# Inverting two groups' softmax sums a stage earlier, and moving the fetch, add and store of finished groups between expert steps

### What does this kernel compute?

```python
x = x + tanh(g_xattn[0]) * L0_xattn(layernorm(x), ctx, ...)   # 16 heads, softmax, Wo
x = x + tanh(g_ffn[0])   * L0_ffn(layernorm(x), ...)
x = x + tanh(g_xattn[1]) * L1_xattn(layernorm(x), ctx, ...)   # 8 heads, clip, softmax, layernorm, gelu
x = x + tanh(g_ffn[1])   * L1_ffn(layernorm(x), ...)          # router, top 2 of 8 experts
# L1_ffn:
logits = xf @ Wr + br
topk_logits, topk_idx = top_k(logits, 2); gates = softmax(topk_logits)
h = relu(einsum('td,edh->teh', xf, W1) + b1)                  # E=8, hidden 512
y = einsum('teh,eho->teo', h, W2) + b2
out = einsum('te,teo->to', dense_gates, y)
```

### What does the change do?

Part two gets a tail: SyncE, after its last store has been issued, loads the sums and numerators of groups 0 and 1, and VectorE takes two reciprocals, still inside part two's block. In part three the load of the numerators and the spread of the inverted sums begin at group 2; the reciprocal of all sums in short form (`recip`) becomes a stage of group 0. In the list, first-batch steps come every 54 units in place of 40, the eight row scatters of each batch's last group stand 4 units apart, and the batch's steps begin 60 units behind the last of them. Fetching the first batch's results is no longer in the list: a group is fetched at steps 1, 5, 9, 13 of the last batch, added four steps later, and stored three steps after that. For groups 4 to 7 all fetches are issued first, each on its own semaphore, then the adds, then the stores. Computation and amounts of expert work are the same.

```diff
@@ end of part two, SyncE and VectorE
                 run_steps(sp, step, ROUNDS - 1)
+                last = UNITS - NBLK
+                sp.wait_ge(o_moved[last % 2], 16 * (last // 2 + 1) + 16)
+                for dst, src in ((sums, runs[S0:2 * S0]), (O_all, runs[0:S0])):
+                    sp.dma_start(dst[:, 0:2, :].rearrange("p g (c t) -> p (g c) t", c=RUNS),
+                                 src[:, :, 0:2 * RUNS, :].rearrange("s h c t -> (s h) c t")).then_inc(first_loaded, 16)
...
                 run_steps(dve, step, count=count, per=4 * ROUND)
+                dve.wait_ge(first_loaded, 32)
+                for g in range(2):
+                    ins = dve.reciprocal(sums[:, g, :], sums[:, g, :])
+                count.step(ins)
@@ the list
-        PLAN = {"cst": 0, "crs": 63, "oT": 222, ...
+        PLAN = {"cst": 0, "recip": 62, "crs": 63, "oT": 222, ...
-        PERIOD, STEP_EVERY, PLAN_READY = 491, 40, 60
+        PERIOD, STEP_EVERY, PLAN_READY = 491, 54, 60
+        FIRST = {"oT": -10, "x1": 50, "x1s": 52, "x1r": 54, "cn": 60, "xn": 62, "recip": 64}
+        def begins(s, g):
+            at = FIRST.get(s, PLAN[s]) if g == 0 else PLAN[s]
+            if s[:4] == "rows" and ends_batch(g):
+                at = PLAN["rows0"] + 4 * int(s[4:])
+            return at + PERIOD * g
...
             for b in range(last):
-                at = PLAN["rows7"] + PERIOD * (FIRST_GROUP[b] + BATCHES[b] - 1) + PLAN_READY
+                at = begins("rows7", FIRST_GROUP[b] + BATCHES[b] - 1) + PLAN_READY
                 events += [(at + STEP_EVERY * n, len(PLAN), step, which) for n, which in enumerate(steps_of(b))]
-                events.append((at + STEP_EVERY * len(steps_of(b)), len(PLAN), fetch, (b,)))
...
             for b, k in steps_of(last):
                 step(b, k)
-                if k >= 6 and done:
-                    combine(done.pop(0))
-            fetch(last)
-            for g in done + list(range(FIRST_GROUP[last], GROUPS)):
-                combine(g)
+                for do, begin in ((fetch, 1), (combine, 5), (store, 8)):
+                    if k >= begin and (k - begin) % 4 == 0 and (k - begin) // 4 < done:
+                        do((k - begin) // 4)
+            for do in (fetch, combine, store):
+                for g in range(done, GROUPS):
+                    do(g)
@@ part three, SyncE
-                for dst, src in ((sums, runs[S0:2 * S0]), (O_all, runs[0:S0])):
-                    sp.dma_start(dst[:, 0, :]...).then_inc(R["first_loaded"], 16)
...
-                sp.dma_start(O_all[:, 1:GROUPS, :]...).then_inc(R["o_loaded"], 16)
+                sp.dma_start(O_all[:, 2:GROUPS, :]...).then_inc(R["o_loaded"], 16)
...
-                    sp.dma_start(sums[H0 * s:H0 * s + H0, 1:GROUPS, :], r_scratch[1:]...)
+                    sp.dma_start(sums[H0 * s:H0 * s + H0, 2:GROUPS, :], r_scratch[2:]...)
...
-                    for g in range(FIRST_GROUP[b], FIRST_GROUP[b] + BATCHES[b]):
-                        ... two loads from y_rows, then_inc(R["fetched"], 16)
-                        sp.wait_ge(R["fetched"], 32 * (g + 1))
+                    elif g < FIRST_GROUP[-1]:
+                        sp.wait_ge(signal, value - 32)
+                    ... two loads from y_rows, then_inc(signal, 16)
@@ part three, VectorE
-                dve.wait_ge(R["first_loaded"], 32)
-                count.step(dve.reciprocal(sums[:, 0, :], sums[:, 0, :]))
-                dve.wait_ge(R["all_loaded"], 16 * GROUPS)
-                dve.reciprocal(recip, recip).then_inc(R["recip"], 1)
+                    if s == "recip" and g == 0:
+                        dve.wait_ge(R["all_loaded"], 16 * GROUPS)
+                        dve.reciprocal(recip, recip).then_inc(R["recip"], 1)
                     if s == "oT":
-                        if g == 1:
+                        if g == 2:
                             dve.wait_ge(R["o_loaded"], 16)
                             dve.wait_ge(R["sums_loaded"], 16 + 16 * S0)
```

More of the change, by code:

```diff
@@ L659, in flamingo_kernel @@
         o_moved = [sem(f"o_moved{b}") for b in range(2)]
+        first_loaded = sem("first_loaded")
+        runs = os_scratch.rearrange("b j s h t -> s h (b j) t")
+        RUNS = GTOK * COLS // UTOK
         S_ps = [psum[:, 2 * b:2 * b + 2, :] for b in range(3)]
@@ L868, in flamingo_kernel @@
         R = {name: sem(name) for name in (
-            "first_loaded sums_loaded all_loaded recip o_loaded w2x_set "
+            "sums_loaded all_loaded recip o_loaded w2x_set "
             "oT y x1s x1r x1b xn cturn cT cst crs cn cnturn knT k k1 v v1 xturn xT pk ev cols up upm h g "
@@ L964, in flamingo_kernel @@
         bank = [psum[:, n, :] for n in range(8)]
-        PLAN = {"cst": 0, "crs": 63, "oT": 222, "cn": 270, "y": 315, "cnturn": 366, "knT": 402, "x1": 404,
+        PLAN = {"cst": 0, "recip": 62, "crs": 63, "oT": 222, "cn": 270, "y": 315, "cnturn": 366, "knT": 402, "x1": 404,
             "x1s": 434, "x1r": 464, "k": 513, "k1": 567, "cturn": 621, "xn": 701, "cT": 746, "xturn": 761,
@@ L1025, in steps_of, with ends_batch, in_order, fetch_done @@
             return [(b, k) for k in range(-3, N_TILES[b] + 1)]
-        def in_order(stage, step, fetch, combine):
+        def ends_batch(g):
+            return g + 1 == FIRST_GROUP[BATCH_OF[g]] + BATCHES[BATCH_OF[g]]
+        def begins(s, g):
[3 more added lines that the diff above has]
+            return at + PERIOD * g
+        def in_order(stage, step, fetch, combine, store):
             last = len(BATCHES) - 1
-            events = [(at + PERIOD * g, n, stage, (s, g, g % 2))
-                      for g in range(GROUPS) for n, (s, at) in enumerate(PLAN.items())]
+            events = [(begins(s, g), n, stage, (s, g, g % 2)) for g in range(GROUPS) for n, s in enumerate(PLAN)]
             for b in range(last):
-                at = PLAN["rows7"] + PERIOD * (FIRST_GROUP[b] + BATCHES[b] - 1) + PLAN_READY
+                at = begins("rows7", FIRST_GROUP[b] + BATCHES[b] - 1) + PLAN_READY
                 events += [(at + STEP_EVERY * n, len(PLAN), step, which) for n, which in enumerate(steps_of(b))]
-                events.append((at + STEP_EVERY * len(steps_of(b)), len(PLAN), fetch, (b,)))
             for _, _, do, which in sorted(events, key=lambda e: e[:2]):
                 do(*which)
-            done = list(range(FIRST_GROUP[last]))
+            done = FIRST_GROUP[last]
             for b, k in steps_of(last):
                 step(b, k)
-                if k >= 6 and done:
-                    combine(done.pop(0))
-            fetch(last)
-            for g in done + list(range(FIRST_GROUP[last], GROUPS)):
-                combine(g)
+                for do, begin in ((fetch, 1), (combine, 5), (store, 8)):
[4 more added lines that the diff above has]
+                    do(g)
+        def fetch_done(g):
+            n = g - FIRST_GROUP[-1]
+            if n < 0:
+                return R["fetched"], 32 * (g + 1)
+            tiles_on = len(range(n, sum(N_TILES), TILE_RING))
+            return tile_loaded[n], 16 * tiles_on + 32
         def nothing(*_):
@@ L1052, in _ @@
             def _(sp):
-                runs = os_scratch.rearrange("b j s h t -> s h (b j) t")
-                per = GTOK * COLS // UTOK
-                for dst, src in ((sums, runs[S0:2 * S0]), (O_all, runs[0:S0])):
-                    sp.dma_start(dst[:, 0, :].rearrange("p (c t) -> p c t", c=per),
-                                 src[:, :, 0:per, :].rearrange("s h c t -> (s h) c t")).then_inc(R["first_loaded"], 16)
+                per = RUNS
                 for g in range(GROUPS):
@@ L1061, in _ @@
                                  runs[S0, :, per * g:per * g + per, :]).then_inc(R["all_loaded"], 16)
-                sp.dma_start(O_all[:, 1:GROUPS, :].rearrange("p g (c t) -> p (g c) t", c=per),
-                             runs[0:S0, :, per:, :].rearrange("s h c t -> (s h) c t")).then_inc(R["o_loaded"], 16)
+                sp.dma_start(O_all[:, 2:GROUPS, :].rearrange("p g (c t) -> p (g c) t", c=per),
+                             runs[0:S0, :, 2 * per:, :].rearrange("s h c t -> (s h) c t")).then_inc(R["o_loaded"], 16)
                 sp.dma_start(RT[:, :], route).then_inc(R["routes_loaded"], 16)
-                sp.wait_ge(R["recip"], 1)
+                sp.wait_ge(R["recip"], 2)
                 sp.dma_start(r_scratch.rearrange("g h t -> (g h) t"), recip).then_inc(R["sums_loaded"], 16)
@@ L1068, in _ @@
                 for s in range(S0):
-                    sp.dma_start(sums[H0 * s:H0 * s + H0, 1:GROUPS, :], r_scratch[1:].rearrange("g h t -> h g t"))\
+                    sp.dma_start(sums[H0 * s:H0 * s + H0, 2:GROUPS, :], r_scratch[2:].rearrange("g h t -> h g t"))\
                       .then_inc(R["sums_loaded"], 16)
@@ L1104, in step, with fetch, store @@
                           .then_inc(w2_loaded[j % RING], 16)
[L1106 to L1110, removed]
+                def fetch(g):
```

(26 more changed lines are left out.)

### What did one profiled run look like?

How to read it: one execution, slowest core, us unless ns; L and a number is a source line. 1 busy time by engine, 2 the same in 40 slices (tenths; PEclk the granted TensorE clock), 3 DMA queues, 4 the chain that set the end, 5 groups by cost and what they waited for, 6 DMA issues and landing times. The chain is left out here.

```text
span 1050.7 us, 32530 instructions
## 1 busy us (share of the span) xinstructions
PE 820.4 (78%) x12147; PEld 669.8 (64%) x12147; DVE 656.9 (63%) x1988; ACT 432.7 (41%) x727; POOL 352.6 (34%) x471
## 2 busy tenths in 40 slices
PE   1874997988989899348998988988987777257990
PEld 1543886877868687235657766765887766256880
DVE  6782775766757577535688899988755434016223
ACT  2451453543535354303434553653434543023450
POOL 4652000000000000011112154444356787525771
PEclk9997999998999999659989998998778999679995
DMA  8688443543535443399999900000223544246664
GB/s 227 220 319 259 135 136 101 144 112 113 141 105 140 118 123 107 110 156 138 141 193 147 104 21 8 17 19 17 66 73 99 145 137 125 58 131 173 169 181 120
DMA packets 127168, 132.55 MB, mean 126 GB/s; under 512 B 14221, under 2 KB 98066, under 8 KB 126896
## 3 DMA queue, kind: packets, MB, share of 16 engines
q1 hardware_dynamic: 122480, 122.09, 50.6%
q0 software_dynamic: 4544, 8.44, 2.4%
HBM read 75.27 MB, written 56.10 MB: 125 GB/s over the span
## 5 line engine op out<-in xcount | busy, mean ns | idle before, releaser
L757 ACT ACTIVATE probs<-psum 128x1024 f32<-128x1024 f32 x64 | 129.2, 2018 | 96.8 <-PE psum L842 96.8
L1308 ACT ACTIVATE hE<-psum,w 128x128 f32<-128x128 f32 x312 | 89.2, 368 | 160.5 <-PE psum L1792 160.5
L817 PE MATMUL psum<-q_stack,window 128*128 128x16 bf16 x4096 | 132.3, 192 | 0.0
L817 PEld LDWEIGHTS psum<-q_stack,window 128*128 128x128 bf16 x4096 | 126.5, 100 | 0.1
L1776 PE MATMUL psum<-sums,hE 128*128 128x128 f32 x624 | 92.8, 295 | 22.6 <-DVE xe L1594 18.3
L1199 POOL DMA_INDIRECT y_rows<-y,y_at x78 | 79.6, 1020 | 85.5 <-DVE y L1584 69.2
L807 PEld LDWEIGHTS psum<-q_content,k_stack 128*128 128x128 bf16 x2048 | 81.4, 100 | 31.9 <-issue 10.7
L1776 PEld LDWEIGHTS psum<-sums,hE 128*128 128x128 f32 x624 | 80.8, 202 | 29.6 <-issue 18.3
L738 POOL COPY v_now<-V_all 128x128 f32 (+1 forms) x64 | 18.9, 297 | 239.2 <-PE psum L833 239.2
L1792 PE MATMUL psum<-xe,w 128*128 128x128 f32 x624 | 90.0, 291 | 11.1 <-POOL w L1209 5.8
L1584 DVE TENSOR_TENSOR y<-psum,w 128x128 f32<-128x128 f32 x78 | 22.7, 291 | 113.7 <-PE psum L1776 79.9
(11 more groups left out here) (246 smaller groups left out, 1603.6 us busy)
## 6 DMA issues: line engine op xcount, KB each, us to landing
sums<-w2e SPq DMA_DIRECT2D x78, 256.0 KB, 2.7
x_rows<-RT SPq DMA_DIRECT2D x2, 8256.0 KB, 73.7
k_stack<-k_scratch SPq DMA_DIRECT2D x64, 192.0 KB, 3.3
os_scratch<-o_sum SPq DMA_DIRECT2D x64, 128.0 KB, 3.8
k_scratch<-k_part SPq DMA_DIRECT2D x8, 768.0 KB, 4.5
q_stack<-q_scratch SPq DMA_DIRECT2D x64, 96.0 KB, 2.2
q_content<-q_scratch SPq DMA_DIRECT2D x64, 96.0 KB, 2.7
q_stack<-q_scratch SPq DMA_DIRECT2D x64, 95.9 KB, 2.3
```

The source lines that it names most:

```text
L757: act.activation(probs[(k + 1) % 2][:, :].rearrange("p (n i) -> p i n", n=BLK), S_ps[(k + 1) % 3].rearrange("p a (i n) -> p (a i) n", n=BL ...
L817: mm = pe.matmul(sv[:, i // 32, i % 32, :], wnd[:, SEQ - 1 - i:SEQ - 1 - i + KEYS], qi[:, i, :], start=False, stop=False, skip_group_check ...
L1308: ins = act.activation(hE[j % 2][:, c, :], hidden(b, j)[:, c * P:(c + 1) * P], ACT.Relu, bias=b1[:, c:c + 1])
```

### How fast was the old version?

| quantity | us |
|---|---|
| three timed runs, median | 1058.55 (1054.18 to 1059.49) |
| the profiled execution | 1052.53, span 1050.7 |
| TensorE busy | 820.4 (78% of the span) |
| VectorE busy | 656.9 (63%) |
| ScalarE busy | 432.7 (41%) |
| GpSimd busy | 352.6 (34%) |

### What was predicted before the run?

The kernel was taken as bound by chains of waits at three places and the engines' fixed order between them; gains 10 + 18 + 4 + 1 = 33 us gave about 1025 us, range 1013 to 1038.

### What happened to the run time?

The kernel now needs 2.7% less time.

The changed kernel takes 1030.02 us (median of 4 runs, 1024.61 to 1031.74) against 1057.74 for the kernel before in the same comparison, 27.7 us faster. The ratio, averaged over the rounds of the comparison, is 0.9733, 95% interval 0.9687 to 0.978.

The account below looks back on a forecast made before the run.

Parts of the forecast that it names:

- the largest term: Between the batches: TensorE's 27.6 us idle, with four serial fetches ahead of the last batch's row loads; 18 us gain claimed.
- The seam between the batches: Between the batches: rows ready when first-batch steps end, nothing fetched between; 18 us gained of TensorE's 27.6 us idle.
- the block of scatters: Between the batches: 6 us kept for first-batch steps stalled behind eight scatters on GpSimd, 1.27 us apart.
- the restart: Between the batches: 3 us of TensorE's 27.6 us idle kept as remaining for starting again.
- The head: Start of part three: group 1 gets its sums already inverted, its product comes at about 458 us, a gain of 10 us.
- the block boundary: Before part three: two reciprocals of 3.35 us stand ahead of it, putting it at about 445 us in place of 436.
- A third statement: Start of part three: the sums for group 2 should land near 477 us, long before they are needed.
- The tail: End of kernel: fetches issued together, adds become the chain, about 3.5 + 9.3 us instead of 15 + 2.3, gain 4.
- The last batch: Last batch's steps: spreading the first batch's adds gives perhaps 1 us, against heavier transfers beside the weight loads.
- The strongest objection of the forecast: Both batches: scatters and fetches stall 78 tiles over a microsecond each, more first-batch steps left behind; about 1064 us; slower 0.02.

### Why was the prediction right, and which step of it was wrong?

**The main cause.** The forecast was 1025 us, 33 us faster, within 1013 to 1038; the kernel took 1030.0, 27.7 us faster. The cause named as the largest term holds. Before, SyncE fetched four finished groups one after another, each pair of loads waiting for the one ahead, before it loaded the last batch's rows, and TensorE stood idle 27.6 us. With these fetches alone put back between the batches the changed kernel took 1043.1 us instead of 1030.0 and TensorE idled 21.1 us. That is 13 of the 28 us. At the seam itself the fetches cost 20.5 us (463.7 us from group 1's product to the last batch's first tile, 443.2 without them there), and the last batch was 4.6 us shorter in exchange.

**The seam between the batches: forecast 18 us, measured 19.3.** The gain is read in two stretches, from group 1's product to group 7's row positions and from there to the last batch's first tile (420.3 + 42.2 us before, 416.7 + 26.5 after). The moved fetches are the larger half: with them and the old list the two stretches took 450.9 us, 11.6 less than before, the time was 1032.8 us, and TensorE idled 13.0 us while GpSimd finished the row scatters. The new list adds 7.7 us to that in the traces (2.8 in the time, within the intervals), and it is worth nothing alone: with the new list and the old fetches the two stretches took 463.7 us, 462.5 before. The forecast kept 6 us for tiles stalled behind the block of scatters. Before, 5 results took 14.1 us behind group 7's positions; at that pace 7 would take 19.8, and they took 25.8, so the block cost 6.0. The forecast kept 3 us for the restart, and here too it was near: the last batch's first tile comes 0.35 us behind the last result of the first batch, but the time from this tile to its result grew from 5.4 to 8.1 us. Counted with these 2.7 us the seam gave 16.5. In this table of the changed kernel by stretches (length; busy us of TensorE, its weight loads, VectorE, ScalarE and GpSimd; granted clock; share of the DMA engines, GB/s) the price is seen:

```profile
880.00:882.00 2.00, 1.35 (x10) 1.17 (x11) 1.83 (x9) 1.03 (x4) 1.71 (x2) 1.00 0.68 191
882.00:884.00 2.00, 1.02 (x8) 0.83 (x8) 1.83 (x7) 0.94 (x4) 1.08 (x2) 1.00 0.30 79
884.00:886.00 2.00, 0.00 (x0) 0.00 (x0) 1.83 (x9) 0.29 (x2) 1.70 (x2) 0.79 0.43 160
886.00:888.00 2.00, 1.65 (x8) 1.68 (x9) 0.21 (x2) 0.00 (x0) 1.39 (x3) 0.50 0.16 52
```

VectorE is busy with the position and plan arithmetic, and TensorE, idle from 883.0 to 886.4, waits for its tile. From 886 to 902 us it was granted 0.50, which is 1.2 of 2.4 GHz, and eight matmuls of a tile took 2.04 us in place of 1.13.

**The head: forecast 10 us, measured 6.2 (6.0 in a second profile).** The head is the stretch from part two's last numerator to group 1's product, 33.9 us before and 27.8 after. The mechanism was right: before, the last of eight loads of the inverted sums was issued at 454.7, landed 12.9 us later, at 467.6, and group 1's product began at 467.7; this wait of 12.5 us is gone. The sizes were off in two terms. The work moved ahead of the block boundary delays part three by 13.2 us behind part two's last numerator, where about 11.2 had been put (445 us for the boundary against 433.8 for the last numerator): loading two groups' sums and numerators took 4.2 and 5.1 us from issue to landing, against 2.7 and 2.9 for one group. And the stages from the boundary to group 1's product took 14.6 us instead of 13, since the short-form reciprocal of 3.35 us comes late, behind a normalization that waits for GpSimd. A third statement failed outright: the sums for group 2 were to land near 477 us, long before they are needed. The last of the eight loads now went out at 469.1 and landed 11.0 us later, at 480.1; group 2's product began at 480.1, and VectorE had stood idle 4.6 us before it (4.0 to 5.3 in five other profiles with this head). So the wait was shortened and moved to group 2: at group 2's product the gain was 1.9 us, 43.1 us behind part two's end against 45.0. The other engines had work in that time (TensorE was busy for 4.2 of the 5 us from 475 to 480), and 2.5 to 5.0 us were still gained at group 7's positions, against a kernel with the old head alone. That kernel took 1034.8 us against 1029.8 beside it, with intervals that overlap.

**The tail: forecast 4 us, measured 4.7.** The serial fetches took 15 us. Issued together, each lands later (medians of 4.9 us for the first load of a pair and 5.1 for the second, instead of 3.0 and 3.3), but the first pair is there after 3.8 us and the adds follow without a pause. This rests on the two traces; no run put the serial fetches back. The Trainium skill ("DMA: Bandwidth & Descriptors", section "Anatomy of one DMA — SWDGE (gpsimd) path") gives a DMA that GpSimd issues about 2.0 us of fixed time plus its bytes over 436 GB/s. An estimate from that page, for a pair of 256 KB loads taken as one transfer, is 3.2 us. The loads here are issued by SyncE; the trace agrees with the rule roughly: 3.6 to 3.8 us from pair to pair while they are serial.

**The last batch: forecast 1 us gained, measured 6.0 lost (4.7 in a second profile).** This is the step that failed. From its first tile to its last result the batch took 102.8 us against 96.9 before. The forecast said that spreading the first batch's adds over the steps would gain a little against heavier transfers beside the weight loads. Of the 6.0 us, 2.7 lie ahead of the batch's first result and belong to the restart, as said; from the first result on it took 94.7 us against 91.5 before, a loss of 3.2 (1.2 to 3.4 in the three other profiles of a batch with the same instructions). So the sign is wrong, and the size is known to a few us only. With fetches, adds and stores all moved behind the batch this part took 82.6 us; with the fetches alone beside it 87.2, with the adds and stores alone 92.7, with both 94.7. The kernel before, four adds close together and no fetches, had 91.5. So the adds and stores cost 10.1 us spread and 8.9 dense, and the fetches up to 2.2 more: spreading gained nothing, and fetching beside the steps costs. The cost isn't at the weight loads, where the forecast looked for it: in the changed kernel's last batch TensorE waited for no load at all (before, 1.6 us for weights), and VectorE waited for results to land.

The adds also take longer beside the steps than alone, as this timeline of the changed kernel shows:

```profile
940.55 1.98 DVE L1633 SCALAR_TENSOR_TENSOR C<-C,wts,X 128x128 f32<-128x128 f32 x4
...
940.86 0.73 POOL L1242 COPY w<-W1E 128x644 f32 x1
...
942.57 1.14 DVE L1638 SCALAR_TENSOR_TENSOR C<-O_all,wts,C 128x128 f32<-128x128 f32 x4
```

Four instructions that take 1.14 us take 1.98 when GpSimd's copy of a tile's weights, 0.73 us, falls among them. Each of the four groups met this once (1.98 to 2.14 us for four); with all adds behind the batch, and no such copy, no one of the 64 instructions took over 0.353 us. The kernel before paid the same (1.71 to 2.24 us), so this is a part of what adds cost beside the steps, and not the loss against before. By the Trainium skill ("SBUF — State Buffer", section "Who interferes with whom") a VectorE instruction with two SBUF inputs contends with a GpSimd instruction that reads SBUF. The trace agrees.

What did grow is the wait for results to land. In the changed kernel's chain of waits (start us, us, what), GpSimd's scatters and weight copies follow each other tile after tile, and then a result's landing holds the chain:

```profile
983.17 0.59 issue
983.77 0.34 POOL w L1242
984.11 0.50 issue
984.61 0.21 POOLq L1241
984.82 4.80 DMA y_rows<-y,y_at
```

VectorE may overwrite a tile's row addresses only when the scatter that used that slot has landed. It waited 10.9 us for this in the last batch (5.3 to 9.2 in the three other profiles of the same instructions), against 2.0 before and 2.3 with nothing beside the steps. This one is at 985 us, long after the last fetch at 951, so the fetches are not the whole of it; why single landings take 4.8 us there stays open. The strongest objection of the forecast, that the scatters and fetches stall all 78 tiles by over 1 us each, did not come about: what was lost is the 6 us at the seam and these few us of the last batch.

**The sum.** Forecast 10 + 18 + 4 + 1 = 33. Measured in the traces: 6.2 + 19.3 + 4.7 - 6.0 = 24.2, and the timed difference of 27.7 is 3.5 more. The tail came out a little larger than forecast, the seam near it, the head smaller, the batch with the opposite sign.

### What carries over to other kernels?

Loads for the next phase should not stand in one queue behind reads that nobody needs yet: moved behind them, fetches that had held TensorE for 21 us cost 4.6 at most. A reordering of compute can be worthless alone and gain with the queue behind it repaired (7.7 us at the seam by the traces, 2.8 in the time), so test the two apart. A wait that is removed can come back one group later: look for the next consumer of the same data. Work put beside a tile loop that runs at its limit isn't hidden: four groups' fetches, adds and stores added 10.5 to 13.2 us to a batch of 89.6, while the adds and stores left for the end, where VectorE waited for transfers anyway, made the tail longer by only 1.9 us (1024.2 us in all; against the 1030.0 of the changed kernel the intervals still overlap).

### What did the runs show of the hardware?

- A VectorE add with two SBUF inputs takes 0.35 us alone; four in a row grew by 0.84 to 1.0 us when a GpSimd copy of 0.73 us started among them, while the copy hardly grew (0.72 to 0.79 us over the whole batch).
- Eight loads of 256 KB issued over 5.4 us land in 4.9 and 5.1 us (medians of four), against 3.0 and 3.3 in pairs: the first add starts 3.8 us behind the first fetch, as in pairs (3.7), and the last group's 10.6 us behind it (1024.71) instead of 15.0.
- TensorE idled 3.3 us before 886.4 and was granted 0.50 from about 886 us to 902, although it was busy for 11.7 of these 16 us; its clock rose at 902, after 5.5 us in which it hardly paused.
- Eight loads of 192 KB, issued over 3.4 us, landed ever later: the first 3.5 us after its issue, the last 11.0 (3.8 and 12.9 for 224 KB each in the kernel before).
